# A decoder block on eight cores: weighing shared with VectorE, Softplus in one step, values in column tiles, and a rewritten end of the feed-forward part

## Chip, cores and metric

The kernel runs on one Trainium2 chip, on all 8 cores at once, each core with one of the 8 batch rows and no traffic between cores. The time is device microseconds of the slowest core. It is written directly against the engines: PE (TensorE), DVE (VectorE), ACT (ScalarE), POOL (GpSimd) and SP (SyncE), which here only issues DMAs.

## What is computed

Per batch row x is 256 tokens of 256 features. Three parts follow each other, each with a residual and a LayerNorm:

```python
# 1. two Mamba layers (d_inner 512, 16 states, conv of 4 taps), then a LayerNorm
xc, z = split(layernorm(x) @ in_w.T)
xc = silu(causal_conv4(xc) + cb)
dt, Bm, Cm = split(xc @ xp_w.T)
dt = softplus(dt @ dtp_w.T + dtp_b)
h = exp(dt * A) * h + dt * xc * Bm         # a scan over the 256 tokens, 512 x 16 states
y = sum over the 16 states of h * Cm, plus xc * D_skip
x = x + (y * silu(z)) @ out_w.T
# 2. cross attention, 16 heads of 16, a mask over keys; softmax(QK) V, then w_o and b_o
# 3. BitNet-like feed-forward, hidden 1024:
h = act_quant(x) @ weight_quant(w1).T      # act_quant: per token, 127 / max|x|
h = silu(depthwise_conv3(h) + conv_b)
out = act_quant(h) @ weight_quant(w2).T    # again needs max|h| of each token
```

## The kernel before

The 256 tokens are two tiles of 128. A *visit* is one tile of one Mamba layer: visits 0 and 1 are the tiles of the first layer, 2 and 3 those of the second. Visit 2 starts from the output of visit 0, visit 3 from that of visit 1, and visits 1 and 3 carry on the scan of the tile before.

**A visit.** ACT normalises, PE turns the tile and projects it (L622), convolves by diagonal matrices (L636), ACT applies Silu, PE projects B, C and dt rows (L661, L675) and z (L652). Softplus is a chain of ACT (Abs L967, Exp L970, Ln L972, Relu L984, Square L978) and DVE (`smaller` L1140, `series` L1147 to L1154) that gives dt; DVE makes `dtx` = dt * xc (L1161), PE turns it (L683), ACT copies it (L996). The 512 x 16 states are 16 *units* of 4 rows of 128 tokens. Each unit needs: an input, made by PE into PSUM (`u_ps`, L707) for even units, by POOL in SBUF (`u_sb`, L1496) for odd ones; a decay, four ACT instructions (L1016); the scan on DVE (L1180); the product with C, `weigh`, on POOL (L1518), into one of three `weighted` buffers; and `add_unit`, four PE transposes that sum it into `y_ps` (L725). After the 16th, `gate` (DVE, L1189) multiplies with silu(z), PE turns and projects the result (L738, L749), and `add_out` adds it to x. DVE also quantises the feed-forward weights in visit 0 (`sum_weights` L1200, `quantise_weights` L1214 to L1220).

**Attention.** Per query tile t there are 8 pairs of heads. A pair goes: `scores` (PE, L810, and the mask, L813), `maximum` (DVE), `exps` (ACT), `turn_probs` (PE, L822), `copy_probs` (ACT), `weigh_values` (PE, L833: weights are the 128x128 turned probabilities, 17 columns move, 16 values and a one for the sum). Then `normalise_o`, `turn_o` (L841), `project_o` (L850), and a LayerNorm. Tile 0's attention runs beside visit 3.

**Feed-forward.** `quantise`, `turn_tokens` (L856), `linear_1` (L871), `unscale` (DVE), then a convolution of 3 taps, the middle on ACT (L1091), the outer two on DVE (L1353, L1357), Silu, `largest` (DVE, L1366: a maximum over 4 channel blocks per instruction), a turn and a second maximum, `scale_rows` (L885), `quantise_hidden` (DVE) in four parts, `linear_2` (L893), the last LayerNorm and the store.

**Order.** Nothing is scheduled at run time. A table `ORDER` of some 430 steps is read once per engine; each engine issues, in that order, the steps that it has a function for, and semaphores hold it where data are not there. An engine is strictly in order, so a step put before another on the same engine delays it. SP issues its loads in a list of its own.

## Time and profile before

| | us |
|---|---|
| median of 3 runs (250.04 to 250.6) | 250.49 |
| the profiled execution's own time | 249.07 |
| its span on the slowest core, core 7 | 247.4 |
| spans of the other cores | 241.9 to 244.0 |

| engine, core 7 | busy us | share |
|---|---|---|
| PE, matmul | 191.1 | 77% |
| PE, weight load | 155.0 | 63% |
| DVE | 169.8 | 69% |
| ACT | 157.9 | 64% |
| POOL | 146.6 | 59% |

The span is from the first to the last instruction of a core; the time has another 1.67 us around it. No engine is busy all through, and the shares are means over stages with different limits, so they are to be read stage by stage. By engine, the chain of work that ended last has 43% PE, 15% POOL, 15% DVE, 14% ACT, 8% issue.

### The profile page before, as it was taken

The numbers are of one execution on the slowest core, as the hardware profiler recorded it, in microseconds if no ns is written. First come the engines' busy times: TensorE is split into PE (matmuls) and PEld (weight loads), VectorE is DVE, ScalarE is ACT, GpSimd is POOL, SyncE is SP. The second block draws the span as 40 slices with busy tenths as digits, with TensorE's granted clock in tenths as the row PEclk, the third lists the DMA queues.
The fourth block names the chain that finished last, engine by engine and source line by source line (L and its number), as shares of the span: only waits on it lengthen the run. The fifth ranks groups of instructions, "written<-read, shape, count | busy, mean of one in ns | idle before, by whom it ended". The sixth has DMA issues, their size and how long they took to land.

```text
span 247.4 us, 3555 instructions; the slowest of 8 cores (241.9 to 247.4 us)
## 1 busy us (share of the span) xinstructions
PE 191.1 (77%) x1146; PEld 155.0 (63%) x1146; DVE 169.8 (69%) x261; ACT 157.9 (64%) x429; POOL 146.6 (59%) x168
## 2 busy tenths in 40 slices
PE   0688499698798998789996887698999999731170
PEld 0575388486577977678874775566878789521030
DVE  2036999968987639889369498866552472689865
ACT  2357598996698789986976685259434773357100
POOL 5700269989999989999979889768712000000001
PEclk9999889979689999799999599559997997555557
DMA  6992899067000004200007000000000000000001
GB/s 122 297 296 85 204 254 336 31 172 258 1 0 0 4 3 139 118 0 0 3 3 257 0 4 0 0 0 0 3 0 0 3 1 3 0 1 0 0 0 42
DMA packets 7142, 16.32 MB, mean 66 GB/s; under 512 B 690, under 2 KB 4658, under 8 KB 6484
## 3 DMA queue, kind: packets, MB, share of 16 engines
q1 hardware_dynamic: 7124, 16.10, 21.6%
q8 instruction: 9, 0.15, 0.2%
q14 instruction: 9, 0.07, 0.1%
HBM read 15.77 MB, written 0.33 MB: 65 GB/s over the span
## 4 chain that ended last, share of the span: by engine, by line
PE 43%; POOL 15%; DVE 15%; ACT 14%; issue 8%; DMA 1%; POOLq 0%; SPq 0%; DVEq 0%; ACTq 0%
POOL weighted L1518 10%; PE y_ps L833 6%; PE u_ps L707 5%; PE y_ps L725 5%; ACT decay L1016 3%; PE bank L636 3%; POOL u_sb L1496 3%; ACT d_ps L1016 3%; PE bank L622 2%; PE bank L822 2%; DVE state L1180 2%; PE bank L810 2%; PE u_ps L893 2%; DVE state L1366 2%; PE y_ps L652 1%
## 5 line engine op out<-in xcount | busy, mean ns | idle before, releaser
L1518 POOL TENSOR_TENSOR weighted<-state,c_rows 128x512 f32<-128x512 f32 x64 | 82.6, 1312 | 11.3 <-PE y_ps L725 7.4
L1496 POOL TENSOR_TENSOR u_sb<-dtx,b_rows 128x512 f32<-128x512 f32 x32 | 43.3, 1365 | 20.0 <-DMA b_rows<-bc_rows_dram 17.2
L1180 DVE TENSOR_TENSOR_SCAN state<-decay,u_ps 128x512 f32<-128x512 f32 x32 | 38.5, 1203 | 15.2 <-PE u_ps L714 7.1
L1180 DVE TENSOR_TENSOR_SCAN state<-d_ps,u_sb 128x512 f32<-128x512 f32 x32 | 38.6, 1205 | 6.1 <-issue 3.6
L707 PE MATMUL u_ps<-b_diag,dtxT 128*128 128x256 f32 x128 | 40.2, 452 | 2.9 <-ACT dtxT L996 2.1
L725 PE MATMUL y_ps<-ident,weighted 128*128 128x128 f32 x256 | 38.9, 291 | 3.8 <-POOL weighted L1518 3.6
L1016 ACT ACTIVATE decay<-dt,negA 128x127 f32<-128x127 f32 x128 | 40.5, 389 | 1.0 <-DVE state L1180 0.6
L1532 POOL TENSOR_TENSOR ln_rstd<-ln_var,minus_half 128x1 f32<-128x1 f32 x8 | 4.7, 583 | 61.3 <-DVE ln_var L1237 61.3
L1016 ACT ACTIVATE d_ps<-dt,negA 128x127 f32<-128x127 f32 x128 | 39.3, 355 | 1.1 <-DVE state L1180 1.1
L725 PEld LDWEIGHTS y_ps<-ident,weighted 128*128 128x128 f32 x256 | 31.7, 153 | 9.1 <-POOL weighted L1518 6.3
L707 PEld LDWEIGHTS u_ps<-b_diag,dtxT 128*128 128x128 f32 x128 | 26.6, 225 | 8.2 <-ACT dtxT L996 3.0
L833 PEld LDWEIGHTS y_ps<-va,pT 128*128 128x128 f32 x128 | 17.3, 213 | 0.4
L833 PE MATMUL y_ps<-va,pT 128*128 128x17 f32 x128 | 17.1, 275 | 0.0
L636 PE MATMUL bank<-conv_in,conv_diag 128*128 128x128 f32 x128 | 15.0, 275 | 0.5 <-ACT conv_in L938 0.5
L636 PEld LDWEIGHTS bank<-conv_in,conv_diag 128*128 128x128 f32 x128 | 14.6, 192 | 0.9 <-issue 0.9
L1060 ACT ACTIVATE c_rows<-bank,negmax 128x256 f32<-128x256 f32 x20 | 8.1, 479 | 8.6 <-DVE negmax L1283 8.6
L1091 ACT ACTIVATE state<-state,taps 128x127 f32<-128x127 f32 (+1 forms) x16 | 6.6, 481 | 9.1 <-DVE state L1341 9.1
L1283 DVE TENSOR_REDUCE negmax<-bank 128x2 f32<-128x512 f32 x10 | 6.5, 685 | 6.4 <-PE bank L813 6.4
L622 PE MATMUL bank<-hT,w_in 128*128 128x128 f32 x64 | 9.4, 310 | 1.5 <-ACT hT L931 1.5
L622 PEld LDWEIGHTS bank<-hT,w_in 128*128 128x128 f32 x64 | 9.0, 223 | 2.3 <-ACT hT L931 1.9
L1200 DVE TENSOR_REDUCE abs_sum<-state 128x1 f32<-128x2048 f32 x2 | 4.6, 2282 | 7.7 <-DMA state<-in_ffn_w 7.7
L683 PE MATMUL bank<-ident,dtx 128*128 128x128 f32 x16 | 3.1, 324 | 6.9 <-DVE dtx L1161 6.9
(199 smaller groups left out, 334.4 us busy)
## 6 DMA issues: line engine op xcount, KB each, us to landing
...
```

Of the source, the lines that this page charges most:

```text
L622: mm = pe.matmul(half_bank(half)[:, e % 2 * W:(e % 2 + 1) * W], w_in[layer(v)][:, k * E + e * P:k * E + (e + 1) * P], hT[:, k, :], start=( ...
L636: mm = pe.matmul(half_bank(half)[:, e % 2 * W:(e % 2 + 1) * W], conv_diag[:, e * CONV + c, :], conv_in[layer(v)][:, e, tile(v) * W + c:til ...
L707: mm = pe.matmul(u_ps[g % 2][:, e * 2 * W:(e + 1) * 2 * W], dtxT[v % 2][:, (chunk(s) + e) * P:(chunk(s) + e + 1) * P], b_diag[v % 2][:, 2 ...
L725: mm = pe.matmul(y_ps[v % 2][:, (chunk(s) + e) * P:(chunk(s) + e + 1) * P], weighted[g % RING][:, e, n, :], ident[:, :], start=False, stop ...
L833: mm = pe.matmul(y_ps[t][:, head * (DK + 1):(head + 1) * (DK + 1)], pT[i % AHEAD][:, h, k, :], va[:, k, head, :], start=(k == 0), stop=(k ...
L1016: a = nc.scalar.activation((decay if on_pe(s) else d_ps)[g // 2 % DECAYS][:, e, n, 1:], dt[v % 2][:, chunk(s) + e, 1:], ACT.Exp, scale=neg ...
L1060: a = nc.scalar.activation(probs[i % AHEAD][:, h, :], pair_bank(t, u)[:, h * L:(h + 1) * L], ACT.Exp, bias=negmax[i % AHEAD][:, h:h + 1])
L1091: nc.scalar.activation(y[:, e, at], hidden[:, e, at.start + 1:at.stop + 1], ACT.Identity, bias=taps[:, e, TAPS:TAPS + 1], scale=taps[:, e, ...
L1180: nc.vector.tensor_tensor_scan(state[:, slot(s), :, :].rearrange("p c l -> p (c l)"), (decay if on_pe(s) else d_ps)[g // 2 % DECAYS][:, :, ...
L1283: nc.vector.tensor_reduce(negmax[i % AHEAD][:, :], pair_bank(t, u)[:, :].rearrange("p (h l) -> p h l", h=2), AX.X, ALU.max, negate=True).t ...
L1496: nc.gpsimd.tensor_tensor(u_sb[g % 2][:, :, :, :], dtx[v % 2][:, chunk(s):chunk(s) + 2, :].unsqueeze(2).to_broadcast([P, 2, 2, W]), b_rows ...
L1518: nc.gpsimd.tensor_tensor(weighted[g % RING][:, :, :, :], state[:, slot(s), :, :].rearrange("p (e n) l -> p e n l", e=2), c_rows[v % 2][:, ...
```

## The change

The edit has these parts; each is visible in the diff, and `ORDER` is rewritten as a whole.

- **Weighing.** Units 9, 11, 13 and 15 of each visit are weighed by DVE instead of POOL: 16 of 64.
- **Softplus** is one ACT instruction into `dt`. Abs, Exp, Ln, Relu, Square, `smaller` and `series` go. ACT loads three tables a visit instead of two (Silu, Softplus, Exp); z is copied out of PSUM by DVE (`copy_z`, visits 0 to 2), and its Silu comes later.
- **Start.** x comes in two separately awaited tiles, the vectors of `w_in` in a small load of their own ahead of the matrix, z is projected after dt, and `sum_weights` stands behind `scale_x`.
- **Values.** The roles are swapped: 32 columns of V are the weights (two heads and zeros around them, `vx`), 128 columns of turned probabilities move, and the output stands in a strip of 32 partitions per pair; 2 pairs (tile 0) or 4 (tile 1) are issued together. The sum comes from `accum_out` of the exponential. Reciprocals are turned and spread by PE (`turn_recip`, `spread_recip`), copied twice by ACT, and multiply the already turned output, so `turn_o` and `copy_oT` go. DVE copies 4 of the 16 turned probabilities.
- **Feed-forward.** Channel blocks 0 to 3 get their three taps from PE by diagonal matrices (`tap_first`, `tap`, loaded by one more DMA of 768 KB in the last visit); blocks 4 to 7 stay as before. For the maxima PE turns `y` into PSUM (`turn_hidden`) and DVE reduces from there, 4 instructions for 4 before; one token at the seam is done apart. Tile 0's scale and quantisation are separate and come earlier. `linear_2` is 2 steps of 8 products, not 4 of 4.
- **Zero products.** `keep_clock` and `add_zeros` issue PE products of a zero 128x128 bf16 matrix with 512 zero columns, 101 in all, at the places that the diff shows; they change no result.

```diff
+WEIGHED_BY_DVE = (9, 11, 13, 15)
+QUIET = ((2, 3, 4, 5, 6, 7), (), (), (4, 5))
...
+            def keep_clock(free, times):
+                for _ in range(times):
+                    pe.matmul(free[:, :], zero_b[:, :], four, start=True, stop=True)
...
             def project_dt(v):
...
                 mm.then_inc(dtraw_ready, 1)
+                if v == 0:
+                    keep_clock(u_ps[0], 5)
...
             def turn_dtx(v):
+                if v == 0:
+                    pe.wait_ge(dt_ready, 1)
+                    keep_clock(u_ps[0], 3)
...
             def add_unit(v, s):
...
+                if s in QUIET[v]:
+                    add_zeros(y_ps[v % 2], 2)
...
+            def weigh_values(t, g):
...
+                first = TOGETHER[t] * g
+                wait_copied(PAIRS * t + first + TOGETHER[t])
                 for h in range(2):
-                    head = 2 * u + h
                     for k in range(TILES):
-                        mm = pe.matmul(y_ps[t][:, head * (DK + 1):(head + 1) * (DK + 1)], pT[i % AHEAD][:, h, k, :],
-                                       va[:, k, head, :], start=(k == 0), stop=(k == TILES - 1))
+                        for u in range(first, first + TOGETHER[t]):
+                            half, r = u // (PAIRS // 2), u % (PAIRS // 2) * ROWS
+                            mm = pe.matmul(y_ps[t][r:r + ROWS, half * P:(half + 1) * P], vx[:, k, 2 * u + h, :],
+                                           pT[(PAIRS * t + u) % AHEAD][:, h, k, :], start=(h == 0 and k == 0),
+                                           stop=(h == 1 and k == TILES - 1))
...
+                if t == 0 and g >= 2:
+                    keep_clock(y_ps[1], 1)
+                if t and g == PAIRS // TOGETHER[1] - 1:
+                    keep_clock(u_ps[0], 3)
...
+            def tap(c):
...
+                for e in (2 * c, 2 * c + 1):
+                    for k in range(TAPS):
+                        mm = pe.matmul(d_bank[c][:, e % 2 * n:(e % 2 + 1) * n], ffn_diag[:, e * TAPS + k, :],
+                                       hidden[:, e, at.start + k:at.stop + k], start=(k == 0), stop=(k == TAPS - 1))
...
+            def turn_hidden(t, half):
...
+                for k in range(KH // 2):
+                    mm = pe.transpose(turned_bank(t, half)[0:n, k * P:(k + 1) * P], y[:, half * KH // 2 + k, rows_of], ident[:, :])
...
+            def softplus(v):
                 act.wait_ge(dtraw_ready, v + 1)
-                nc.scalar.activation(sp_exp[:, :, :], bank[1][:, :].rearrange("p (e l) -> p e l", e=KE),
-                                     ACT.Abs).then_inc(abs_ready, 1)
...
+                nc.scalar.activation(dt[v % 2][:, :, :], bank[1][:, :].rearrange("p (e l) -> p e l", e=KE),
+                                     ACT.Softplus).then_inc(dt_ready, 1)
+                act.preload_act_table_set(EXP)
...
+            def weigh(v, s):
+                if s not in WEIGHED_BY_DVE:
+                    return
+                g = UNITS_N * v + s
...
+                after(ve, y_added, g - RING + 1)
+                ve.wait_ge(scanned, g + 1)
+                nc.vector.tensor_tensor(weighted[g % RING][:, :, :, :],
+                                        state[:, slot(s), :, :].rearrange("p (e n) l -> p e n l", e=2),
+                                        c_rows[v % 2][:, 2 * pair(s):2 * pair(s) + 2, :].unsqueeze(1).to_broadcast([P, 2, 2, W]),
+                                        ALU.mult).then_inc(dve_weigh_done, 1)
...
             def largest(t, half):
...
-                nc.vector.tensor_reduce(fold[:, half, 0:n], y[:, half * KH // 2:(half + 1) * KH // 2, at].rearrange("p k l -> p l k"),
-                                        AX.X, ALU.max, apply_absolute_value=True).then_inc(fold_step, 1)
+                nc.vector.tensor_reduce(into, turned_bank(t, half)[rows_of, :], AX.X, ALU.max,
+                                        apply_absolute_value=True).then_inc(peak_step, 1)
```

**Where instructions move.** On DVE, the end of visit 0 as it was (`dtx1` is visit 1's product, `gated` the gate of visit 0, L1180 the scans):

```order
L1180 SCALAR_TENSOR_TENSOR state<-decay0,u_ps0 128x512
L1133 TENSOR_TENSOR b_diag1<-ident,bank0 128x1024
L1140 TENSOR_SCALAR dtx1<-sp_exp 128x512
L1147 SCALAR_TENSOR_TENSOR dt1<-sp_ln,bank1 128x512
L1150 SCALAR_TENSOR_TENSOR bank0<-bank0,dtx1 128x512
L1154 SCALAR_TENSOR_TENSOR dt1<-dt1,bank0 128x512
L1161 TENSOR_TENSOR dtx1<-dt1,xc1 128x512
L1180 SCALAR_TENSOR_TENSOR state<-d_ps0,u_sb0 128x512
```

and as it is now (L1348 the scans, L1361 DVE's weighing, L1370 the copy of z), ending in the gate at L1377:

```order
L1348 SCALAR_TENSOR_TENSOR state<-decay1,u_ps1 128x512
L1361 TENSOR_TENSOR weighted0<-state,c_rows0 128x512
L1361 TENSOR_TENSOR weighted2<-state,c_rows0 128x512
L1348 SCALAR_TENSOR_TENSOR state<-d_ps1,u_sb1 128x512
L1361 TENSOR_TENSOR weighted1<-state,c_rows0 128x512
L1361 TENSOR_TENSOR weighted0<-state,c_rows0 128x512
L1370 COPY zs1<-y_ps1 128x512
```

Visit 1's `dtx` now stands ahead of scan 6 of visit 0 instead of between scans 12 and 13, the four DVE instructions of the old Softplus are gone, and the gate of visit 0 stands ahead of visit 1's first scan, where four scans preceded it.

On DVE at the start, where `sum_weights` (L1388, L1200 before) stood ahead of `dtx0`:

```order
L1320 TENSOR_TENSOR b_diag0<-ident,bank0 128x1024
L1328 TENSOR_TENSOR dtx0<-dt0,xc0 128x512
L1388 TENSOR_REDUCE abs_sum<-state 128x1 x2
L1370 COPY zs0<-y_ps0 128x512
L1348 SCALAR_TENSOR_TENSOR state<-decay0,u_ps0 128x512
```

Both weight sums now lie between `dtx0` and the first scan. On DVE near the end, tile 1 of the feed-forward part (L1542 `unscale`, L1612 and L1615 `quantise_hidden` of tile 0, L1554 and L1558 the outer taps, L1567 `largest`):

```order
L1542 TENSOR_TENSOR state<-y_ps1,sp_exp 128x4x128
L1542 TENSOR_TENSOR state<-bank0,sp_exp 128x4x128
L1612 TENSOR_TENSOR state<-state,y_ps0 128x4x127
L1615 TENSOR_SCALAR state<-state 128x4x127
L1554 SCALAR_TENSOR_TENSOR state<-state,taps 128x129 x2
L1558 SCALAR_TENSOR_TENSOR state<-state,taps 128x129 x2
L1554 SCALAR_TENSOR_TENSOR state<-state,taps 128x129 x2
L1558 SCALAR_TENSOR_TENSOR state<-state,taps 128x129 x2
L1612 TENSOR_TENSOR state<-state,y_ps0 128x4x127
L1615 TENSOR_SCALAR state<-state 128x4x127
L1567 TENSOR_REDUCE peak<-bank0 128x1
```

The two `unscale` of tile 1 stand together, where both maxima of tile 0 lay between them, eight outer taps are left of sixteen, and the quantisation of tile 0 is in the gaps.

## Rows read from the trace of the kernel before

**Rows 1.** Cores: span and mean granted TensorE clock.
```profile
core 7: 247.4 us, clock 0.849
...
die 0 (median of its cores): 243.0 us, clock 0.868
```

**Rows 2.** Windows, core 7: busy us of each engine, granted clock, DMA share, GB/s.
```profile
0.00:28.70 28.70, 15.41 (x93) 12.71 (x93) 11.78 (x23) 14.02 (x26) 7.91 (x30) 1.00 0.71 194
28.70:71.90 43.20, 37.14 (x201) 30.34 (x202) 38.52 (x34) 36.68 (x112) 38.86 (x32) 0.84 0.54 166
71.90:106.00 34.10, 30.80 (x203) 26.47 (x201) 24.25 (x28) 29.25 (x85) 32.14 (x35) 0.95 0.13 48
106.00:141.00 35.00, 30.89 (x190) 25.65 (x191) 24.49 (x28) 28.20 (x81) 32.51 (x33) 0.92 0.14 46
141.00:177.60 36.60, 31.21 (x173) 23.92 (x172) 28.48 (x34) 21.51 (x65) 30.36 (x34) 0.85 0.00 1
177.60:191.00 13.40, 12.93 (x87) 11.15 (x87) 5.55 (x15) 6.13 (x14) 2.58 (x4) 0.87 0.00 0
191.00:213.90 22.90, 22.02 (x165) 19.15 (x166) 11.67 (x34) 13.04 (x32) 0.55 (x1) 0.85 0.01 2
213.90:241.40 27.50, 10.66 (x45) 5.63 (x44) 21.89 (x60) 9.09 (x19) 0.55 (x1) 0.51 0.00 0
```

**Rows 3.** Source line L1189, the four gate products: ns min/median/max, first and last start.
```profile
L1189 DVE TENSOR_TENSOR gated<-y_ps,zs x4: 666/691/692, 71.9 to 177.6; 128x512 f32<-128x512 f32 x4
```

**Rows 4.** Costliest groups: busy us, mean ns, idle before, what ended it.
```profile
L1518 POOL TENSOR_TENSOR weighted<-state,c_rows 128x512 f32<-128x512 f32 x64 | 82.6, 1312 | 11.3 <-PE y_ps L725 7.4
L1496 POOL TENSOR_TENSOR u_sb<-dtx,b_rows 128x512 f32<-128x512 f32 x32 | 43.3, 1365 | 20.0 <-DMA b_rows<-bc_rows_dram 17.2
L1180 DVE TENSOR_TENSOR_SCAN state<-decay,u_ps 128x512 f32<-128x512 f32 x32 | 38.5, 1203 | 15.2 <-PE u_ps L714 7.1
...
L1200 DVE TENSOR_REDUCE abs_sum<-state 128x1 f32<-128x2048 f32 x2 | 4.6, 2282 | 7.7 <-DMA state<-in_ffn_w 7.7
```

**Rows 5.** Source line L1161, VectorE's product of two SBUF tiles: ns min/median/max.
```profile
L1161 DVE TENSOR_TENSOR dtx<-dt,xc x4: 691/1240/1802, 26.7 to 134.3; 128x512 f32<-128x512 f32 x4
```

**Rows 6.** Timeline of POOL, 61 to 69 us: start us, us.
```profile
61.20 2.93 POOL L1496 TENSOR_TENSOR u_sb<-dtx,b_rows 128x512 f32<-128x512 f32 x2
...
65.77 2.49 POOL L1496 TENSOR_TENSOR u_sb<-dtx,b_rows 128x512 f32<-128x512 f32 x2
```

**Rows 7.** Chain that ended last, 10 to 30 us: start us, us, what.
```profile
12.73 3.59 PE bank L636 x32
...
18.17 1.93 PE y_ps L652 x4
...
20.73 1.28 ACT L955
...
28.11 0.61 ACT dtxT L996
```

**Rows 8.** The same chain, 177 to 247 us.
```profile
192.66 0.43 PE bank L813 x2
...
199.40 0.86 PE y_ps L850 x4
...
200.70 1.69 PE y_ps L833 x16
...
213.91 1.83 PE y_ps L850 x4
...
223.37 2.01 DVE state L1366 x2
...
229.98 0.53 DVE state L1357 x2
...
234.97 1.23 PE bank L885 x2
```

**Rows 9.** The same chain, 160 to 180 us.
```profile
162.52 0.96 PE bank L813 x2
```

More of the change, by code:

```diff
@@ new lines @@
+    ("weigh_values", 0, 3), ("copy_recip", 0), ("root_1", 1), ("norm_1", 1), ("spread_recip", 0), ("turn_q", 1),
+    ("add_bias", 1), ("copy_xqT", 1), ("copy_recip_rows", 0), ("project_q", 1), ("normalise_o", 0), ("project_o", 0),
+    ("copy_q", 1), ("scores", 1, 0), ("scores", 1, 1), ("add_o", 0), ("root_2", 0), ("maximum", 1, 0),
+    ("maximum", 1, 1), ("exps", 1, 0), ("maximum", 1, 2), ("exps", 1, 1), ("turn_probs", 1, 0), ("maximum", 1, 3),
+    ("exps", 1, 2), ("turn_probs", 1, 1), ("norm_2", 0), ("quantise", 0), ("dve_copy_probs", 1, 1), ("maximum", 1, 4),
@@ L639, in convolve @@
                 mm.then_inc(conv_ready, 1)
+                if v == 0 and half:
+                    keep_clock(y_ps[1], 6)
             def project_z(v):
@@ L805, in scores @@
                     after(pe, scanned, t * UNITS_N * VISITS)
-                after(pe, pT_copied, first - 2 if t and g else first)
-                pairs = range(GROUP[t] * g, GROUP[t] * (g + 1))
+                    after(pe, recip_rows_copied, t)
+                wait_copied(PAIRS + first - 4 if t and g else PAIRS * t + first)
+                pairs = range(first, stop)
                 for u in pairs:
@@ L882, in scale_rows, with tap_first @@
-            def scale_rows():
-                pe.wait_ge(diag2_ready, 1)
+                if t and half:
+                    keep_clock(u_ps[0], 1)
+            def tap_first(c):
+                pe.wait_ge(tap_diag_loaded, 32)
+                wait_copied(PAIRS + (4, 7)[c])
+                pe.wait_ge(edges_ready, 1)
+                pe.wait_ge(hidden_ready, 1)
+                n = P - 1
+                for e in (2 * c, 2 * c + 1):
+                    for k in range(TAPS):
+                        mm = pe.matmul(first_bank[c][:, e % 2 * n:(e % 2 + 1) * n], ffn_diag[:, e * TAPS + k, :],
+                                       hidden[:, e, k:k + n], start=(k == 0), stop=(k == TAPS - 1))
+                mm.then_inc(first_tapped, 1)
```

743 lines of the change are left out of this document (438 added, 305 removed).

## The prediction

> **What bounds the kernel now.** Take the cores first, since the time is the slowest core's. Core 7 spans 247.4 us and the median core of die 0 243.0 at a granted clock of 0.868 against 0.849 [rows 1]: the slowest core is some 4 us behind, and a lower clock is what sets it apart. Then the stages, which I cut at the four gate products [rows 3] and where the tail's chain changes engine [rows 2]:
>
> - start to the first `dtxT`, 28.7 us, no engine full;
> - to gate 0, 43.2 us: DVE busy 38.5 and POOL 38.9. DVE has the weight quantisation beside 20 scans;
> - gate to gate, 34.1, 35.0 and 36.6 us: POOL busy 32.1, 32.5 and 30.4, PE 30.8, 30.9 and 31.2, DVE 24.3, 24.5 and 28.5, ACT 29.3, 28.2 and 21.5. POOL has 1.312 us for each of 64 products with C and 1.365 for each of 32 inputs; its 11.3 us of idle before the products are mostly waits for `y_ps` to free a buffer [rows 4]. The scans of even units wait 15.2 us for PE's inputs, partly since an input waits for the long chain to `dtxT`;
> - gate 3 to tile 1's scores, 13.4 us: PE busy 12.9;
> - scores to `project_o` of tile 1, 22.9 us: PE busy 22.0;
> - to the end of `linear_2`, 27.5 us: PE 10.7 of it at a granted clock of 0.51, DVE 21.9;
> - the last norm and the store, 6.0 us (247.4 less 241.4).
>
> So it is POOL with PE close behind in the Mamba part, PE in the attention, and a latency chain at half clock in the feed-forward part.
>
> **Start, to gate 0.** The chain shows convolve 12.7 to 16.3, z 18.2 to 20.1, `dtxT` copied at 28.1 [rows 7]. Between z and `dtxT` lay z's Silu, a table load of 1.28, five ACT and five DVE instructions. Now z is behind dt and Softplus is one ACT instruction. The smaller first loads save about 0.9 us ahead of the convolution (estimate). By an estimate from these rows, the rows of dt are projected at 17.3 (18.2 less 0.9), copied after the table load by 17.9, and dt's projection ends near 19.3 (four products of 128 columns, at 0.224 by the convolution's rows, and waits). Then PE has five zero products, z (1.93 at full clock) and three more zeros before it turns `dtx`. A masking product with 512 bf16 columns took 0.43 us for two at full clock [rows 8] and 0.96 for two at half clock [rows 9], so a zero product is 0.215 or 0.48. `dtxT` comes near 24.3, 4.4 us earlier. That gain does not reach the scans: DVE must now do both weight sums, 2 x 2.28 us [rows 4], between `dtx` (ready near 20.8, after Softplus at 0.61 and the product at 0.69) and scan 0, and the quantisation after it. So I sum DVE from 20.8 to gate 0: 38.5 of the old window, less 4.8 for four scans of visit 1 that now come after the gate (1.20 each [rows 4]), plus 4.6 of sums, 1.4 of the mask's two steps, 5.0 of weighing (below), 1.4 of two copies of z, less 2.8 for four steps of the old Softplus (each of these at the 0.69 of the gate, which has their size [rows 3]): 43.3. With 3.4 us idle (4.7 before) gate 0 stands at 67.5 for 71.9: **-4.4**. Bounds: 64.1 with no idle, 71.9 with the old chain's idle and more.
>
> **What a product on DVE costs.** The nearest row is `dtx`, the same operation on two SBUF tiles of the same size: 0.691 us alone, 1.802 at most, median 1.240 [rows 5]. The slow ones fell beside POOL's products; POOL then took 2.93 us for two inputs, against 2.49 for two undisturbed [rows 6]. I take 1.25 on DVE and 0.5 of delay on POOL for each of 16; the ends are 0.69 and 1.80 on DVE, 0 and 0.7 on POOL.
> The Trainium skill (SBUF — State Buffer, "Who interferes with whom") has it that a VectorE operation with two SBUF inputs and a GpSimd operation that reads SBUF exclude each other for the whole instruction. By that rule POOL would lose 0.69 for each rather than 0.5, 3 us over the kernel; the 0.44 of the two rows is less than that.
>
> **Gate to gate.** POOL loses 4 x 1.25 a visit (its pitch [rows 6]) and pays 4 x 0.5: -3.0, to 29.1, 29.5 and 27.4. DVE gets 5.0 and a copy of 0.7 (not in visit 3), and loses 2.8: 27.2, 27.4, and in visit 3, where the old Softplus lies ahead of gate 2 and the attention's maxima stay, 33.5. ACT loses five steps of 512 columns (0.61, as `dtxT` [rows 7]), gets one and another table load of 1.28 a visit: -1.2, to 28 and 27. PE keeps 30.8 to 31.2, some of it at half clock. All four now stand at 27 to 31, so none frees the others: PE is next at about 31. The old windows had 2.0 and 2.5 us over POOL's load. The stall for `u_ps` shrinks, as from the rows of dt to `dtxT` there are three DVE and four ACT steps fewer. I take 31.9 and 32.3. Visit 3 is DVE's: 33.5 plus 2.3 of stalls, 35.8. Sum 100.0 for 105.7: **-5.7**. Bounds: 93 (PE at 30, DVE's products at 0.7) and 108. The late DMA of diagonals, 768 KB, has an idle queue in the last visit (DMA share 0.00) [rows 2]; nothing, and if it came late `tap_first` would wait at the start of the feed-forward part. SP stands at the end of its list then.
>
> **Gate 3 to scores.** `turn_recip`, `spread_recip` and some 10 zero products (2.2 us) come in, the swapped values of three steps and `turn_probs` of tile 0 move ahead. PE is full in both; half clock goes. 13.0 for 13.4: **-0.4**.
>
> **Attention of tile 1.** Two pairs of values took 1.69 us [rows 8], 0.85 a pair. Now a pair has four products of 128 columns. The convolution's 16 such products took 3.59 us [rows 7], 0.224 each: 0.90 a pair if strips run one after another, 0.22 if four strips run at once. I take half of the way in time, 0.5 a pair (nearest to neither; no row shows a strip of columns). Eight pairs save 2.8. Tile 0's last pairs, its turn and projection (0.86 [rows 8]) leave this stage, 2.6; tile 0's taps on PE (6 x 0.224 x 2 = 2.7) come in. A clock of 0.85 means half clock for 0.3 of 22.9 us, 3.4 us to win, of which I take 1.5. DVE takes 4 of 8 copies off ACT. Against it, `normalise_o` of tile 1 now stands behind an outer tap that waits for ACT (+0.3). 19.0 for 22.9: **-3.9**, between 16 and 23.
> The Trainium skill (TensorEngine Tiling (Array Packing), "Key Properties") says that changing the tiling mode drains TensorE. That speaks against this step, as strips and full-width turns alternate; no row here has a price for it. By the rule the strips gain little or nothing, which is part of rival 1.
>
> **Feed-forward.** `project_o` took 1.83 us at half clock and 0.86 at full; `scale_rows` took 1.23 at half clock [rows 8]. PE's 10.7 us would be 5.4 at full clock. Of the 5.3 between, I put 4.0 on the path, as nearly all PE does here is waited for. The maxima of tile 0, 2.01 us for two, lay between the two `unscale` of tile 1: -2.0. Eight outer taps at 0.265 (0.53 for two) go: -2.1. The two maxima at the end, also 2.0, become a turn (0.5 at full clock) and one maximum of 0.69 after the last Silu: -0.8. The table load, 1.28, leaves this stage, but DVE's maxima hid it: 0. New are a quantisation round of tile 0 ahead of the taps (+0.6, the part not hidden by ACT's middle taps), the chain through peak and seam (+0.7) and some four zero products on the path (+0.9). -8.9 +2.2 = -6.7. 20.8 for 27.5: **-6.7**, between 18 and 25.5.
>
> **Sum.** -4.4 -5.7 -0.4 -3.9 -6.7 = -21.1. 249.07 - 21.1 = 228.0, which is the profiled execution; the median of the runs is 1.4 above it, 229.4. With more even clock the slowest core should lose part of its 4 us behind the median core; I take 1.4 of that. **228.0**.
>
> **Rivals.**
>
> 1. *DVE becomes the bound, and strips gain nothing.* The 16 products take 1.80 each (waiting for POOL's to end) and the values gain nothing (0.90 a pair, PE 3 us longer). 16 x 0.55 = 8.8, of which the visits bound by DVE or nearly so pay about 6; 228 + 6 + 3 = 237. For it: DVE has 33.5 us in visit 3, and POOL is seldom idle. Against: the median of [rows 5] is 1.24.
> 2. *Everything packs better.* With three engines below 30 us, a visit runs at 30.5 and gate 0 at 64.5: -3.0 and -3.2 more, and strips run four at a time, -2: 228 - 8 = 220. For it: the waits for `y_ps` and `u_ps` of rows 4 were for an engine that was behind. Against: PE's 31 us.
> 3. *The zero products stand in the way: slower.* They are in PE's queue ahead of products that others wait for. If the clock is not held, each is 0.48 us, 101 x 0.48 = 48 us. PE is full in the Mamba part and the attention, so much of it would be on the path. The gains above that hang on clock (about 6 us) would go too: from 228 + 6 = 234 the kernel is slower than 250.5 as soon as 17 of the 48 us are on the path; with half, 258. For it: half clock is found in every stage but the first [rows 2], also where PE was 85% busy. Against: most stand right behind a product on which PE would next wait for ACT or DVE.
> 4. *Softplus or column strips do not run as told*, for instance with a Softplus of 3 us instead of 0.61, four on the path: +10, 238. Taken with 1.
>
> **How the numbers follow.** Forecast (222 to 233) 0.5; rival 1 with 4 (233 to 243) 0.2; rival 2 (214 to 222) 0.2; rival 3 0.05; the parts cancel and it stays within 0.2% 0.01; the rest is between 243 and 250, 0.04. The range 217 to 239 leaves out the ends of rivals 1 and 2, rival 3 and the rest. A measurement of this kernel can tell about 0.2% from no change. Faster 0.94, same 0.01, slower 0.05.
>
> **What would show it.** Gates near 67.5, 99.4, 131.7 and 167.5 us. DVE's products near 1.25 us on average, with a floor of 0.69, and POOL's pitch beside them longer than 1.26. Granted clock over 0.95 from gate 0 on, and over 0.8 after `project_o`, where it was 0.51. Values of tile 1 at under 0.9 us a pair. 20 to 21 us from `project_o` to the last `linear_2`. I am wrong if a visit stays at 34 us or more although POOL has 29.5 (then PE or the order bounds), if the clock after `project_o` stays at 0.5, or if zero products end waits of other engines.

## The result, and the profile after

The changed kernel took 228.88 and 229.19 us; the kernel before, beside it, 250.55 us (median of four runs, 250.04 to 250.69). The ratio is 0.9145, 95% interval 0.912 to 0.9169, that is -21.4 us. Forecast were 228.0 us, in a range of 217 to 239. (In three further runs of this kernel, and in most runs of the experiments, some cores showed a much lower clock than the rest and took some 12 us more, which makes the plain median 240.42; those cores are left out of all that follows, and small differences are read from the mean of the cores that remain.)

The cores of the profiled run (228.88 us), against [rows 1]:

```profile
core 7: 227.2 us, clock 0.978
die 0 (median of its cores): 226.3 us, clock 0.981
```

The clock of the eight cores is 0.98 to 1.00 for 0.85 to 0.87 (1.00 is 2.4 GHz, 0.50 is 1.2), and the slowest core is 1 us behind the median core, for 4 before. The stages of core 7, cut at the first `dtxT`, the four gates, the scores of tile 1, its `project_o`, and the last `linear_2`, as in [rows 2]:

```profile
core 7: us, PE busy (x) PEld busy (x) DVE busy (x) ACT busy (x) POOL busy (x), PEclk, DMA share, GB/s
0.00:22.70 22.70, 18.22 (x102) 11.80 (x103) 6.39 (x15) 10.70 (x20) 8.79 (x30) 1.00 0.81 218
22.70:67.80 45.10, 38.71 (x224) 31.17 (x222) 38.80 (x36) 34.75 (x102) 31.04 (x23) 0.92 0.61 173
67.80:100.80 33.00, 30.37 (x209) 26.12 (x208) 27.67 (x30) 28.63 (x84) 29.34 (x34) 1.00 0.15 49
100.80:134.60 33.80, 29.07 (x197) 24.59 (x198) 26.93 (x31) 27.06 (x79) 28.28 (x27) 1.00 0.16 44
134.60:167.40 32.80, 30.54 (x200) 23.14 (x199) 30.31 (x40) 25.56 (x88) 29.52 (x34) 1.00 0.08 29
167.40:181.30 13.90, 13.40 (x109) 8.88 (x107) 6.29 (x17) 5.73 (x17) 2.00 (x3) 1.00 0.00 1
181.30:200.40 19.10, 16.66 (x163) 10.14 (x162) 13.74 (x37) 12.76 (x45) 0.55 (x1) 1.00 0.01 2
200.40:221.20 20.80, 18.12 (x125) 12.72 (x125) 16.36 (x49) 6.45 (x17) 0.55 (x1) 1.00 0.00 1
```

No engine is full between the gates, and POOL, with 28.3 to 29.5 us, has less to do than PE. The large groups, by line (mean ns of one behind the busy time), answer to [rows 4, 5]:

```profile
L1743 POOL TENSOR_TENSOR weighted<-state,c_rows 128x512 f32<-128x512 f32 x48 | 62.3, 1313 | 9.3 <-PE y_ps L799 7.4 <-DVE state L1348 1.9
L1719 POOL TENSOR_TENSOR u_sb<-dtx,b_rows 128x512 f32<-128x512 f32 x32 | 45.0, 1414 | 23.5 <-DMA b_rows<-bc_rows_dram 20.1 <-DVE state L1348 3.3
L1361 DVE TENSOR_TENSOR weighted<-state,c_rows 128x512 f32<-128x512 f32 x16 | 17.6, 1100 | 4.6 <-issue 3.4 <-PE y_ps L799 1.0
```

A product on DVE takes 1.10 us on the mean of 16 (0.66 to 1.75). The timeline shows why, first of DVE, then of POOL (start us, us, engine, line):

```profile
88.50 1.36 DVE L1361 TENSOR_TENSOR weighted<-state,c_rows 128x512 f32<-128x512 f32 x1 [0.66 <-issue]
...
93.08 1.63 DVE L1361 TENSOR_TENSOR weighted<-state,c_rows 128x512 f32<-128x512 f32 x1 [0.30 <-PE y_ps L799]
```
```profile
89.27 1.72 POOL L1719 TENSOR_TENSOR u_sb<-dtx,b_rows 128x512 f32<-128x512 f32 x1
92.89 1.28 POOL L1719 TENSOR_TENSOR u_sb<-dtx,b_rows 128x512 f32<-128x512 f32 x1
```

At 93.08 DVE comes behind a product of POOL that ends at 94.17, and ends 0.54 us after it; at 89.27 POOL comes while DVE's product still runs, and pays 0.45. DVE's 1.36 at 88.50 lies partly beside the product of POOL before that. In these rows whoever comes second waits. On core 7, 12 of the 16 products of DVE start while one of POOL runs; 7 times a product of POOL starts behind one of DVE, and six of these take 1.71 to 1.72 us for the usual 1.27.

The chain of waits, first around the first `dtxT`, then from `project_o` to the last `linear_2` (start us, us, engine, tile, line), against [rows 7] and [rows 8]:

```profile
22.22 0.44 PE bank L749 x4
...
200.41 1.13 PE y_ps L949 x4
201.54 0.65 PE u_ps L653 x3
...
215.91 1.14 PE bank L653 x4
...
218.38 0.60 PE bank L653 x2
```

`dtx` is turned at 22.2, and its copy starts at 22.7 for 28.1. `project_o` of tile 1 takes 1.13 for 1.83, and the chain holds several groups of zero products (L653), though which of them would be replaced by waiting only an experiment tells.

### The profile page after: what moved, and what is told of

Its sections match the earlier page's. It is cut to its first block, busy times and chain, and to the rows that moved or that the text cites. A ratio compares the mean times of both kernels' runs of the same rounds, so it can differ in the third digit from the quotient of the medians.

```text
span 227.2 us, 3911 instructions; the slowest of 8 cores (224.6 to 227.2 us)
## 1 busy us (share of the span) xinstructions
PE 195.1 (86%) x1318; PEld 148.6 (65%) x1318; DVE 169.6 (75%) x258; ACT 151.6 (67%) x446; POOL 131.3 (58%) x152
## 4 chain that ended last, share of the span: by engine, by line
PE 40%; ACT 25%; DVE 11%; POOL 11%; issue 8%; DMA 3%; POOLq 0%; ACTq 0%; DVEq 0%
ACT d_ps L1174 6%; ACT decay L1174 5%; POOL weighted L1743 5%; DVE state L1348 4%; PE y_ps L653 4%; ACT c_rows L1220 4%; PE y_ps L799 4%; POOL u_sb L1719 4%; PE u_ps L778 3%; DMA b_rows<-bc_rows_dram 3%; PE u_ps L653 2%; PE y_ps L710 2%; PE y_ps L918 2%; ACT L1110 2%; PE bank L827 2%
## 5 line engine op out<-in xcount | busy, mean ns | idle before, releaser
L1743 POOL TENSOR_TENSOR weighted<-state,c_rows 128x512 f32<-128x512 f32 x48 | 62.3, 1313 | 9.3 <-PE y_ps L799 7.4
L1719 POOL TENSOR_TENSOR u_sb<-dtx,b_rows 128x512 f32<-128x512 f32 x32 | 45.0, 1414 | 23.5 <-DMA b_rows<-bc_rows_dram 20.1
L1348 DVE TENSOR_TENSOR_SCAN state<-decay,u_ps 128x512 f32<-128x512 f32 x32 | 38.5, 1204 | 7.4 <-PE u_ps L785 3.4
L1348 DVE TENSOR_TENSOR_SCAN state<-d_ps,u_sb 128x512 f32<-128x512 f32 x32 | 38.6, 1207 | 3.9 <-POOL u_sb L1731 2.3
L799 PE MATMUL y_ps<-ident,weighted 128*128 128x128 f32 x256 | 36.4, 279 | 3.2 <-POOL weighted L1743 2.8
L778 PE MATMUL u_ps<-b_diag,dtxT 128*128 128x256 f32 x128 | 34.6, 400 | 2.5 <-ACT dtxT L1154 1.6
L778 PEld LDWEIGHTS u_ps<-b_diag,dtxT 128*128 128x128 f32 x128 | 23.9, 199 | 7.2 <-ACT dtxT L1154 1.9
L1361 DVE TENSOR_TENSOR weighted<-state,c_rows 128x512 f32<-128x512 f32 x16 | 17.6, 1100 | 4.6 <-issue 3.4
L653 PE MATMUL y_ps<-zero_b 128*128 128x512 bf16 x41 | 13.4, 438 | 4.4 <-POOLq L1672 4.4
L1320 DVE TENSOR_TENSOR b_diag<-ident,bank 128x1024 f32<-128x1024 f32 x4 | 4.8, 1209 | 8.7 <-PE bank L728 8.7
L653 PEld LDWEIGHTS y_ps<-zero_b 128*128 128x128 bf16 x41 | 4.2, 108 | 8.2 <-POOLq L1672 4.4
L653 PE MATMUL u_ps<-zero_b 128*128 128x512 bf16 x34 | 9.5, 380 | 0.0
L710 PE MATMUL y_ps<-w_mix,hT 128*128 128x512 f32 x16 | 8.3, 647 | 0.0
```

Source lines behind the costliest of these rows:

```text
L653: pe.matmul(free[:, :], zero_b[:, :], four, start=True, stop=True)
L710: mm = pe.matmul(y_ps[v % 2][:, :], hT[:, k, :], w_mix[layer(v)][:, W_Z + k * E:W_Z + (k + 1) * E], start=(k == 0), stop=(k == KD - 1))
L778: mm = pe.matmul(u_ps[g % 2][:, e * 2 * W:(e + 1) * 2 * W], dtxT[v % 2][:, (chunk(s) + e) * P:(chunk(s) + e + 1) * P], b_diag[v % 2][:, 2 ...
L799: mm = pe.matmul(y_ps[v % 2][:, (chunk(s) + e) * P:(chunk(s) + e + 1) * P], weighted[g % RING][:, e, n, :], ident[:, :], start=False, stop ...
L1348: nc.vector.tensor_tensor_scan(state[:, slot(s), :, :].rearrange("p c l -> p (c l)"), (decay if on_pe(s) else d_ps)[g // 2 % DECAYS][:, :, ...
L1361: nc.vector.tensor_tensor(weighted[g % RING][:, :, :, :], state[:, slot(s), :, :].rearrange("p (e n) l -> p e n l", e=2), c_rows[v % 2][:, ...
```

## The experiments

Each experiment was profiled and timed in five rounds beside the kernel before. The table has the mean span of the cores kept over all runs, and the stages of each profile as the median over the cores kept in it, worked out from the starts of the four `gated` products, the first score of tile 1, its `project_o`, and the end of `linear_2`. Core means of the kernel before were 243.3, 243.7 and 243.3 in the three sessions; the changed kernel was timed in its own session only. Its mean and those of the `a_` experiments are known to some 0.2 to 0.35 us, as the cores scatter by 1.2 to 2.2. The expectations speak mostly of the slowest core's time: 228.9 us stands there for the 226.3 of the table, and some 249 for 243.5.

| kernel | cores' mean | gate 0 at | visit 1 | visit 2 | visit 3 | to scores | attention | feed-forward |
|---|---|---|---|---|---|---|---|---|
| before | 243.3 | 70.6 | 34.1 | 35.1 | 33.0 | 13.4 | 22.7 | 27.7 |
| after | 226.3 | 66.1 | 32.9 | 33.8 | 32.8 | 13.9 | 19.2 | 20.8 |
| `a_no_zeros` | 226.6 | 66.2 | 32.8 | 33.6 | 33.2 | 12.7 | 19.2 | 22.3 |
| `a_zeros_mamba_only` | 226.6 | 66.4 | 32.9 | 33.9 | 32.8 | 12.7 | 19.2 | 22.1 |
| `a_zeros_not_in_attention` | 227.1 | 66.2 | 32.9 | 33.8 | 32.8 | 12.7 | 19.2 | 22.7 |
| `a_zeros_from_scores` | 225.6 | 66.1 | 32.9 | 33.8 | 32.8 | 12.7 | 19.4 | 20.8 |
| `a_values_one_by_one` | 230.3 | 66.1 | 32.9 | 33.8 | 33.0 | 15.2 | 22.3 | 20.7 |
| `a_pool_weighs_all` | 233.6 | 68.1 | 35.7 | 34.1 | 35.6 | 13.9 | 19.2 | 20.8 |
| `a_taps_undone` | 229.6 | 65.6 | 32.9 | 33.8 | 33.2 | 13.9 | 19.9 | 23.1 |
| `a_table_late` | 224.0 | 65.7 | 31.8 | 32.2 | 32.8 | 13.9 | 19.9 | 20.8 |
| `a_both` | 222.4 | 65.6 | 31.8 | 32.2 | 32.8 | 12.7 | 19.4 | 20.8 |
| `b_zeros` | 244.3 | 72.6 | 35.5 | 34.8 | 33.0 | 14.1 | 21.6 | 26.4 |
| `b_softplus` | 239.8 | 68.4 | 32.2 | 33.6 | 34.4 | 13.5 | 22.3 | 27.9 |
| `b_dve_weighs` | 246.1 | 72.8 | 33.0 | 35.2 | 35.5 | 14.1 | 21.7 | 27.7 |

Within one kernel most cores agree on a stage to 0.1 us, save for a clock dip here and there; gate 0 varies by 2 to 4. The 36.6 us of core 7's visit 3 in [rows 2] was such a dip: the other seven cores of the kernel before took 33.0 to 34.2. The same 5 us of that visit, on core 7 and then on core 2 (PE busy, number of its instructions, ..., clock third from the end):

```profile
160.00:165.00 5.00, 5.00 (x14) 2.44 (x13) 2.41 (x4) 3.58 (x13) 4.27 (x4) 0.50 0.00 0
160.00:165.00 5.00, 5.00 (x34) 3.75 (x33) 4.09 (x6) 4.71 (x14) 5.00 (x5) 1.00 0.00 0
```

### The zero products

**`a_no_zeros`**

```
 def keep_clock(free, times):
-    for _ in range(times):
-        pe.matmul(free[:, :], zero_b[:, :], four, start=True, stop=True)
+    pass
 def add_zeros(into, times):
-    for _ in range(times):
-        pe.matmul(into[:, :], zero_b[:, :], four, start=False, stop=False, skip_group_check=True)
+    pass
```

> The changed kernel without any of its 101 zero products. Clock theory (the forecast): the clock falls again where PE waits, above all after project_o of tile 1 (0.5 to 0.6 in place of 1.00 from there to the last linear_2), and the time rises by the terms given for the clock, 4.0 in the feed-forward part and 1.5 in the attention, plus up to 2 in the Mamba part, less the 0.9 to 3 us that the zero products lie on the path: 231 to 236 us. Rival 3 (zero products stand in the way): the time falls, to 227 or less, whatever the clock does.

Measured: 226.6 against 226.3, neither theory; the difference is no larger than what the means can tell. Without the zero products the stretch ahead of the scores takes 1.2 us less, the feed-forward part 1.5 more. Windows of core 2 without zero products, from the last scores of tile 1 on (before that, from gate 3 on, the clock is 1.00):

```profile
192.20:195.40 3.20, 1.67 (x37) 1.28 (x37) 1.55 (x6) 2.43 (x6) 0.00 (x0) 1.00 0.02 5
195.40:199.40 4.00, 4.00 (x16) 3.61 (x16) 2.39 (x9) 1.39 (x3) 0.55 (x1) 0.57 0.00 0
199.40:204.40 5.00, 3.19 (x33) 2.80 (x33) 4.72 (x16) 1.69 (x5) 0.00 (x0) 1.00 0.00 0
204.40:209.40 5.00, 3.99 (x32) 3.35 (x31) 4.93 (x15) 3.43 (x9) 0.00 (x0) 1.00 0.00 0
209.40:217.20 7.80, 4.53 (x19) 2.63 (x19) 4.12 (x13) 0.00 (x0) 0.00 (x0) 0.72 0.00 0
```

The clock (third number from the end) is full except for 4 us at `project_o` and part of the last 8, where in the kernel before it was near half throughout. So most of the clock is there without them; PE is busy with its own work for 3.2 and 4.0 of 5 us in the two windows at 1.00 behind `project_o`.

**`a_zeros_mamba_only`**, **`a_zeros_not_in_attention`** and **`a_zeros_from_scores`** switch them off in part:

```
+quiet_from, quiet_to = ORDER.index(("turn_gated", 3)), ORDER.index(("weigh_values", 1, 1))
-for what, *where in ORDER:
+for i, (what, *where) in enumerate(ORDER):
+    zeros_on = i <= quiet_from or i > quiet_to
```

(`zeros_on` gates `keep_clock`. `a_zeros_mamba_only` has no second term, `a_zeros_from_scores` has `("scores", 1, 0)` as its end.)

> The changed kernel with its zero products only up to turn_gated of visit 3; none in the attention of tile 1 and the feed-forward part. Clock theory: gates as in the changed kernel (67.8 to 167.4 us); from project_o of tile 1 to the last linear_2 about 24 us for 20.8 at a clock near 0.5; in all 231 to 234 us. Rival 3: the last parts get shorter by the zero products that lie on the chain of waits there (some 4 us), 225 us.

> The changed kernel without the zero products between turn_gated of visit 3 and project_o of tile 1; all others stay. Theory (those ahead of the scores only stand in the way, those behind project_o pay): gate 3 to scores 12.7 us for 13.9, attention 19.2 as before, 20.8 from project_o to the last linear_2; 1.2 us less in all, 227.7 for 228.9 us, and 224.4 to 225.2 for the median core. Rival (the clock behind project_o depends on those in the attention): that stretch takes 22 us, as without zero products, and the time is 229 us.

> The changed kernel without the zero products between turn_gated of visit 3 and the scores of tile 1 (behind turn_q, turn_recip and spread_recip, and among tile 0's values); all others stay, those in the attention of tile 1 too. Theory: those ahead of the scores only stand in the way, those from the scores on hold the clock in the feed-forward part: gate 3 to scores 12.7 us for 13.9, attention 19.2, 20.8 from project_o to the last linear_2, and 225.0 us for the median core against 226.2 of the changed kernel. Rival: zero products ahead of the scores matter for the clock after the attention too: that stretch takes over 22 us, and nothing is gained.

Measured: 226.6, 227.1 and 225.6. The second was a miss and told most: with the feed-forward part's own zero products but none in the attention, that part took 22.7 us, as with none at all (22.3). Between the limits of the last two kernels lie only five zero products, two behind `spread_recip` and three behind the last values of tile 1, right ahead of `project_o`: these 1.1 us pay 1.9 (22.7 to 20.8). The first 6 us from `project_o` on, on core 2 without the five (`a_zeros_not_in_attention`) and with them (the changed kernel):

```profile
196.70:202.70 6.00, 5.05 (x21) 3.67 (x22) 4.00 (x16) 2.56 (x6) 0.55 (x1) 0.72 0.00 0
197.90:203.90 6.00, 5.08 (x32) 4.01 (x33) 4.85 (x18) 2.53 (x6) 0.55 (x1) 1.00 0.01 3
```

The eight zero products ahead of the scores stand in the way (13.9 to 12.7), at a clock of 1.00 either way. The medians of the visits do not change by more than 0.4 us in any of these.

**`b_zeros`** puts 99 of them into the kernel before, behind the nearest steps that it has (in the feed-forward part the groups are larger: five behind `project_o` for three), e.g.

```
 def project_out(v):
...
     mm.then_inc(out_ready, 1)
+    if v + 1 < VISITS:
+        keep_clock(y_ps[v % 2], 3)
```

> The kernel before with the zero products alone, in as many groups of the same size behind the same steps as the change has them; where it has no such step (the turn and spreading of the reciprocals, the seam) they stand behind the nearest one. Theory 1 (as forecast: a full clock after project_o of tile 1 is worth 4.0 us, and 1.5 in the attention): from project_o of tile 1 to the last linear_2 the clock rises from 0.5 to over 0.9 and the stretch takes 23 to 24 us for 27.7; in all 243 to 245 us for 249. Theory 2 (zero products bring as little here as in the changed kernel, where leaving them out cost 1.0 to 1.6 us of that stretch and gave 1.2 back ahead of the scores): 248 to 250 us, though the clock rises.

Measured: 244.3 against 243.7; ratio 1.0082 (1.0014 to 1.015), slightly slower if anything, and no gain. Theory 2. Last part of the feed-forward stage of core 2, before and then with zero products:

```profile
217.20:236.60 19.40, 7.33 (x33) 3.51 (x30) 15.47 (x38) 6.28 (x13) 0.00 (x0) 0.51 0.00 1
```
```profile
221.00:239.10 18.10, 8.71 (x43) 4.12 (x43) 14.79 (x38) 5.29 (x12) 0.00 (x0) 0.81 0.00 1
```

The clock rises from 0.51 to 0.81 there (the cores' mean clock over the kernel from 0.87 to 0.92), and the stage takes 1.3 us less, not 4; the attention takes 1.1 less, near the 1.5 of the forecast. Visit 1 (35.5 for 34.1), the stretch ahead of the scores (+0.7) and gate 0 (2.0 later, though it varies by more) give it back. So the clock has a price here, but zero products cost as much as they buy.

### DVE weighs

**`a_pool_weighs_all`**

```
-WEIGHED_BY_DVE = (9, 11, 13, 15)
+WEIGHED_BY_DVE = ()
...
+WEIGHS = iter(sorted(step for step in ORDER if step[0] == "weigh"))
+ORDER = [next(WEIGHS) if step[0] == "weigh" else step for step in ORDER]
```

> The changed kernel with all 64 products with C on POOL, in the order of their numbers. If POOL bounds a visit without the move (the forecast), each visit gets four products of 1.26 us, and DVE's slack does not pay: POOL busy 34 to 35 us a visit, visits of 35 to 36 us for 33.2, in all 234 to 238 us. Rival (PE, or the chain of ACT, bounds the visits, and POOL had slack): 228 to 230 us, visits within 0.5 us of those of the changed kernel. If DVE's products cost it as much as they give POOL (rival 1), the time does not rise either.

Measured: 233.6, +7.3: 2.0 before gate 0, 2.8 in visits 1 and 3 each (visit 1 on most cores 35.5 to 36.7, on three 34.0). POOL bounds these visits again; here are core 2 up to gate 0 and in its visit 3, where POOL (last time in the row) is busy for 33.5 of 35.7 us:

```profile
20.80:67.05 46.25, 38.42 (x233) 29.70 (x231) 34.46 (x34) 34.57 (x102) 32.59 (x27) 1.00 0.55 170
135.20:170.90 35.70, 30.88 (x200) 23.09 (x199) 27.09 (x36) 24.93 (x85) 33.46 (x39) 1.00 0.01 2
```

Up to gate 0 DVE (third time in the row) has 34.5 us, for 39.1 in the changed kernel on this core, and the gate still comes later: DVE's load by itself does not set gate 0. POOL's groups:

```profile
L1747 POOL TENSOR_TENSOR weighted<-state,c_rows 128x512 f32<-128x512 f32 x64 | 80.7, 1280 | 4.6 <-PE y_ps L803 2.6 <-DVE state L1352 1.9
L1723 POOL TENSOR_TENSOR u_sb<-dtx,b_rows 128x512 f32<-128x512 f32 x32 | 43.2, 1357 | 23.3 <-DMA b_rows<-bc_rows_dram 19.9 <-DVE state L1352 3.3
```

With DVE's products beside them these are 1313 and 1414 ns: (0.033 x 48 + 0.057 x 32) = 3.4 us for 16 products, 0.21 each. Visit 2 rose by 0.3 only, so something else bounds it, see the table load below.

**`b_dve_weighs`** has the same four units on DVE, in the order of the kernel before:

```
 def weigh(v, s):
+    if s not in WEIGHED_BY_DVE:
+        return
...
+    after(ve, y_added, g - RING + 1)
+    ve.wait_ge(scanned, g + 1)
+    nc.vector.tensor_tensor(weighted[g % RING][:, :, :, :],
...
```

> The kernel before with units 9, 11, 13 and 15 of a visit weighed on DVE alone, at the place in the order at which POOL did it. Theory (POOL bounds the visits of the kernel before, as forecast): gate to gate 32.5 to 33.5 us for 34.1 and 35.1, visit 0 two us shorter, 238 to 240 us for the median core against 243.4. Rival (in this order DVE then waits for PE to free a buffer, with the scans of the next visit behind it, and the gain needs the change's order): 243 us or more.

Measured: 246.1, +2.8; ratio 1.0115 (1.0035 to 1.0196), so slower by 0.4 to 2%. Visit 1 gains 1.1, gate 0 comes 2.2 later and visit 3 takes 35.5 for 33.0. The move by itself makes that kernel slower; it needs the order written for it. That the scans queued behind DVE's wait are the cause is what I expected; no run separates it.

### Softplus, and where its table is loaded

**`b_softplus`**

The steps `exponentials`, `relus`, `square` (ACT), `smaller` and `series` (DVE) are taken out; in their place stands, shortened:

```
+act.wait_ge(dtraw_ready, v + 1)
...
+nc.scalar.activation(dt[v % 2][:, :, :], bank[1][:, :].rearrange("p (e l) -> p e l", e=KE),
+                     ACT.Softplus).then_inc(dt_ready, 1)
+act.preload_act_table_set(EXP_LN)
```

> The kernel before with Softplus in one ScalarE instruction alone (a table of its own loaded ahead of it, the exponential's behind it; the five ACT and five DVE steps of before are left out). If it runs as told, an instruction of 0.60 us: the first dtxT starts 3 to 4 us earlier (25 for 28.9), gate 0 one to two earlier, and each visit gains 0.3 to 1, since DVE loses 2.8 us and PE's inputs wait less for dtxT; in all 245 to 247 us for 249. Rival: POOL bounds the visits and DVE's sums wait for their DMA, so gate 0 and the visits stay, 248.5 or more.

Measured: 239.8, -3.9, from 16 cores of 56: `dtxT` copied at 26.1 for 29.0, gate 0 2.2 earlier, visits 1 and 2 -1.9 and -1.5, visit 3 +1.4. `dtxT`, gate 0 and the sum are as told; visits 1 and 2 gained more, and visit 3, told to gain, lost. This is weaker than the other results: it rests on these 16 cores alone, whose mean is known to 0.6 us. Whole runs took 252.09 to 255.56 us, and by them the ratio to the kernel before is 1.0242 (1.0158 to 1.0325), that is slower.

**`a_table_late`.** In the changed kernel ACT does this ahead of visit 3 (timeline of core 7), and the chain goes on by DMA:

```profile
123.36 1.28 ACT L1128 ACT_TABLE_LOAD   x1
124.66 0.27 ACT L1134 ACTIVATE low_rows<-bank 16x128 f32<-16x128 f32 x1
124.94 0.27 ACT L1135 ACTIVATE low_rows<-bank 32x128 f32<-32x128 f32 x1
126.46 0.60 ACT L1140 ACTIVATE dt<-bank 128x512 f32<-128x512 f32 x1 [1.25 <-PE bank L735]
```
```profile
125.24 1.42 DMA bc_rows_dram<-low_rows
126.67 6.41 DMA b_rows<-bc_rows_dram
```

The rows that dt's products, the store and the broadcast wait for are copied behind a table load that only the later Softplus needs, and after its load ACT waits 1.25 us for PE. The edit:

```
 def silu_z(v):
...
-    if v + 2 != VISITS:
-        act.preload_act_table_set(SOFTPLUS)
...
 def softplus(v):
+    if v:
+        act.preload_act_table_set(SOFTPLUS)
```

> The changed kernel with Softplus's table loaded behind the copies of the rows (in visits 2 and 3 the load of 1.28 us lies between z's Silu and these copies, and the rows' copy, store and broadcast wait for it). Theory (the rows of the next visit are late in visits 2 and 3): each of the two visits gains 0.5 to 1.2 us, 224 to 225 us for the median core. Rival (PE, 30 us busy of 33 a visit, bounds them): visits of 33.8 and 32.8 us as before, no change.

Measured: 224.0, -2.3. Visits 1 and 2 (in which those of 2 and 3 are prepared) take 31.8 for 32.9 and 32.2 for 33.8. ACT now, on core 7:

```profile
120.63 0.26 ACT L1132 ACTIVATE low_rows<-bank 16x128 f32<-16x128 f32 x1
121.20 1.28 ACT L1138 ACT_TABLE_LOAD   x1
122.49 0.60 ACT L1140 ACTIVATE dt<-bank 128x512 f32<-128x512 f32 x1
```

The load lies where ACT waited. The attention's median is 0.7 higher (19.9 for 19.2): three of eight cores still take 19.2, and five take up to 20.3 with a clock dip there (0.91 from 180 to 200 us on core 7, 1.00 on core 1).

### The values, and the taps

**`a_values_one_by_one`**

```
-for h in range(2):
-    for k in range(TILES):
-        for u in range(first, first + TOGETHER[t]):
+for u in range(first, first + TOGETHER[t]):
+    for h in range(2):
+        for k in range(TILES):
```

> The changed kernel with the products of the values pair after pair, so that consecutive products go to the same 32 columns and not to different ones. If strips overlap only when neighbours in the queue go to different columns: a pair takes 0.9 us (tile 1 now 0.25, tile 0 now 0.5), 6.8 us more PE for 12 us of attention that is bound by PE, of which I expect 3 to 6 on the path: 232 to 235 us. If the short time of a pair comes from something else (32 columns are cheaper by themselves), no change: 229 us.

Measured: 230.3, +4.0; all of it before `project_o`, 1.4 ahead of the scores and 3.1 in the attention. The chain on core 2, first of the changed kernel, then of this one (x16 are two pairs, x32 four):

```profile
173.48 1.00 PE y_ps L918 x16
189.07 1.01 PE y_ps L918 x32
190.08 1.53 PE bank L992 x12
```
```profile
176.91 1.46 PE y_ps L918 x16
192.97 2.39 PE y_ps L918 x32
201.51 3.60 PE y_ps L918 x32
```

A pair takes 0.25 us with four strips in turn, 0.50 with two, and 0.60 to 0.73 alone. Same products, only their order differs. The 3.60 of the last group is a matter of the clock (third from the end):

```profile
201.51:205.11 3.60, 3.60 (x34) 2.98 (x34) 1.16 (x4) 3.04 (x6) 0.00 (x0) 0.64 0.00 0
```

On four cores that group ran at 1.00 and took 2.39 on the chain like the one before (read on core 3), and their attention took 21.5 us; on the other four the clock fell to 0.58 to 0.64 in it, and they took 23.1. The median of 22.3 lies between the two. On a core that keeps its clock the order of the products by itself costs 1.4 us ahead of the scores and 2.4 in the attention.

**`a_taps_undone`**

```
-("tap", 0), ... ("tap", 1), ("silu_tapped", 0), ... ("silu_tapped", 1), ("silu_hidden", 1),
+("middle_tap", 1, 0), ("outer_taps", 1, 0), ("middle_tap", 1, 1), ("outer_taps", 1, 1),
+... ("silu_half", 1, 0), ... ("silu_half", 1, 1),
```

(Steps of `ORDER`, shortened; the same for tile 0.)

> The changed kernel with all taps of the feed-forward part on ACT and DVE again, as in the kernel before (four middle taps and 16 outer ones a tile), its Silus by half tile, its maxima still by way of PSUM, its zero products kept. By the term of the forecast (eight outer taps of 0.265 us less in that stretch): from project_o of tile 1 to the last linear_2 23 us for 20.8, 231 us in all. Rival (the taps on PE bring more than their DVE time, since ACT's Silus no longer wait for DVE): 24 us or more in that stretch, 232 to 234 us. If taps on PE bring nothing, 20.8 and 229 us. The clock there stays above 0.9 if the zero products set it; if PE's own work (its taps among it) sets it, it falls below 0.9.

Measured: 229.6, +3.3: 2.3 in the feed-forward part, 0.7 in the attention, where the outer taps of tile 0 now lie. Its clock in that part, with the zero products kept, is 0.85 for 1.00 in the changed kernel (core 2), so the 2.3 us hold both what DVE's eight taps take and what the clock loses without PE's taps:

```profile
199.70:222.70 23.00, 16.62 (x89) 9.30 (x89) 18.47 (x57) 6.47 (x15) 0.55 (x1) 0.85 0.00 1
```

### Both edits

`a_both` leaves out the zero products ahead of the scores and loads the table late.

> Both edits at once: no zero products between turn_gated of visit 3 and the scores of tile 1, and Softplus's table loaded behind the copies of the rows. If both do what their theories say, they add up: 223 to 224 us for the median core, 226 to 227 us in all. If each is off the path, 226 and 229.

Measured: 222.4, -3.9 (-2.3 and -0.7 alone). Whole runs took 225.18, 226.25 and 227.14 us, against 228.88 and 229.19 of the changed kernel. By the cores' mean and by the stages this is the fastest version. The ratio to the kernel before beside it does not show it, 0.9141 (0.9054 to 0.9228) against 0.9145. One reason is that the slowest core of the kernel before took 249.32 us in that session (median) for 250.55 in that of the changed kernel.

## Why the prediction was right, and where not

The stages of core 7 changed by -20.2 us in all, for -21.1 forecast, and the run took 228.88 for 228.0. Not every step behind that sum held, and it is partly luck that the misses cancelled. On the cores' mean the change is worth 17.0 us (243.3 to 226.3); the slowest core gained more since its clock dip in visit 3, 3.6 us, went as well. The forecast took 1.4 for "more even clock"; the slowest core's lag behind the median core fell from 4 to 1.

- **Gate 0**: -4.4 forecast, -4.1 on core 7, -4.5 on the median core. `dtxT` came 1.0 us earlier than the 24.3 forecast: Softplus alone moved it from 29.0 to 26.1, and the 3.4 us from there to 22.7 are the start's, z's and the zero products', which no run separates. The gate's term was right by luck. "So I sum DVE from 20.8 to gate 0 ... 43.3. With 3.4 us idle" was 40.7 busy and 6.3 idle, and with four products less on DVE the gate came 2.0 later, not earlier. The row (DVE is the third time):

```profile
20.80:67.80 47.00, 40.61 (x233) 32.13 (x231) 40.70 (x37) 34.76 (x102) 31.04 (x23) 0.93 0.60 170
```

- **A product on DVE**: 1.25 forecast, 1.10 measured; POOL's delay 0.5 forecast, 0.21 measured. The Trainium skill (SBUF — State Buffer, "Who interferes with whom") has the two operations exclude each other for the whole instruction; the rows at 93.08 and 89.27 agree, with one waiting for the other's end. POOL's delay was right in size where it occurs, 0.44 in six cases against the 0.44 of [rows 6], but it occurs 7 times and not 16, since DVE mostly is the one that comes second.
- **Gate to gate**: -5.7 forecast, -6.1 on core 7, so right in the sum, by misses that cancelled. "31.9 and 32.3" and 35.8 for visit 3 were 33.0, 33.8 and 32.8. Of visit 3, "33.5 plus 2.3 of stalls" was 30.3 plus 2.5: DVE's four products took 3.8 for 5.0, and its other operations 2.0 less than before, for which no run shows the cause. PE (30.5) and POOL (29.5) had as much to do. The 36.6 from which the gain was counted was a clock dip of this one core; the median core went from 33.0 to 32.8, and by the medians the three visits gained 2.6 us in all. Visits 1 and 2 were dearer by 1.1 and 1.5, and the step that failed is "ACT ... gets one and another table load of 1.28 a visit: -1.2, to 28 and 27": ACT's load came out so (28.6 and 27.1), but I did not look at what is queued behind the table load. With the load moved they took 31.8 and 32.2, the forecast's numbers.
- **Gate 3 to scores**: -0.4 forecast, +0.5 measured. "PE is full in both; half clock goes": the zero products that I let fill waits are 1.2 us on the path.
- **Attention**: -3.9 forecast, -3.8 on core 7, again with a cancelled miss. "I take half of the way" was 0.5 a pair for 0.25 in tile 1, and 0.50 in tile 0. At 0.25 the eight pairs save 4.8 us of PE and not 2.8, yet the stage gained no more; PE is busy for 16.7 of 19.1 us, for 22.0 of 22.9 before, and what bounds the stage now no run separates. The Trainium skill (TensorEngine Tiling (Array Packing), "Key Properties") says that a change of the tiling mode drains TensorE; no run here shows a drain by itself. Values and full-width turns alternate, and on the chain above the four pairs at 189.07 fill 1.01 us up to the next full-width product at 190.08, so whatever a change of mode costs is small beside the 3.4 us that four pairs took before.
- **Feed-forward**: -6.7 forecast, -6.7 on core 7. The sum held, its parts not: "Of the 5.3 between, I put 4.0 on the path" gave the clock 4.0, and 0.9 back for zero products. Leaving all zero products out costs 1.5, and the zero products in the kernel before, which took the clock from 0.51 to 0.81 in its last 19 us, gave 1.3. The taps on PE measured 2.3 for the forecast's 2.1, but with clock in it. The rest, some 3 us, is what the shorter chain (the moved and re-routed maxima, for which the forecast had 2.8) and PE's own denser work bring; no run separates these two.
- **Rivals.** Rival 3 was half right: the zero products are in the way in one stage and pay in another, and their sum, 0.3 us, cannot be told from nothing; it is far from 17. Rival 1 fell by 1.10 for 1.80 and 0.25 a pair for 0.90. Rival 2 was right that four strips run at once; its visits of 30.5 and gate 0 at 64.5 were not reached, even by `a_both` (31.8 to 32.8, and 65.6). Rival 4 fell: Softplus is one instruction of 0.60.

Together, from 243.3 to 226.3 for the cores' mean: undoing the weighing on DVE costs 7.3, the strips 4.0, the taps 3.3, the zero products about nothing; Softplus alone gave 3.9 to the kernel before, on few cores. These come from two different kernels and are not to be summed. The new start, the maxima by way of PSUM and the rest of the rewritten order were not undone by themselves.
